# A two-layer decoder on one core: one transpose moved later, one block of copies held back, and wide filler matmuls in place of narrow ones

**Profiler page.** The page is one execution under the profiler, slowest core; times in us unless marked ns, Lnnn a source line. Parts: engine busy times, 40 slices in busy tenths (PEclk is TensorE's granted clock), DMA queues, the critical chain, the costliest instruction groups (busy, mean ns, idle before and its releaser), DMA issues.

```text
span 595.3 us, 9052 instructions
## 1 busy us (share of the span) xinstructions
PE 461.2 (77%) x2784; PEld 373.1 (63%) x2784; DVE 401.5 (67%) x1385; ACT 220.1 (37%) x658; POOL 196.8 (33%) x296
## 2 busy tenths in 40 slices
PE   8978996300034786999999988899998998799980
PEld 7964474200011364989999877787787774699850
DVE  6866889999899955535433385778754556666553
ACT  3638323100006123043443032799983353044300
POOL 6046800400000031356584127301103320477263
PEclk9989998755565998699999999999999997899995
DMA  9611497381000986122121310410008101155623
GB/s 228 143 47 49 43 32 40 85 155 29 9 0 11 344 262 142 36 63 63 54 72 63 98 54 1 123 55 2 1 21 243 56 2 62 45 166 164 128 82 116
DMA packets 49458, 50.43 MB, mean 85 GB/s; under 512 B 14576, under 2 KB 42468, under 8 KB 49188
## 3 DMA queue, kind: packets, MB, share of 16 engines
q1 hardware_dynamic: 40916, 35.01, 26.0%
q0 software_dynamic: 8048, 14.74, 10.4%
q10 hardware_dynamic: 448, 0.11, 0.1%
HBM read 37.48 MB, written 9.32 MB: 79 GB/s over the span
## 4 chain that ended last, share of the span: by engine, by line
PE 50%; DVE 29%; DMA 6%; ACT 5%; issue 4%; POOL 4%; ACTq 1%; SPq 0%; POOLq 0%; DVEq 0%
PE ps L1242 43%; DVE big L1963 8%; PE ps L1245 7%; DVE mtmp L1958 4%; POOL big L945 2%; DVE big L2319 1%; DMA big<-Vc_r 1%; DVE rk L2311 1%; ACT N_r L993 1%; DVE big L2010 1%; DVE big L2011 1%; DVE big L2044 1%; ACT big L963 1%; ACTq L1085 1%; DMA ctxT_r<-normed,source 1%
## 5 line engine op out<-in xcount | busy, mean ns | idle before, releaser
L1242 PE MATMUL ps<-ident 128*128 128x128 f32 (+1 forms) x292 | 61.9, 376 | 74.5 <-DVE big L2002 56.1
L1242 PEld LDWEIGHTS ps<-ident 128*128 128x128 f32 x292 | 44.7, 236 | 82.1 <-DVE big L2002 56.5
L1242 PE MATMUL ps<-ctxT_r,big 128*128 128x128 f32 (+1 forms) x616 | 82.8, 284 | 1.9 <-ACT big L963 1.0
L1242 PEld LDWEIGHTS ps<-ctxT_r,big 128*128 128x128 f32 (+1 forms) x616 | 75.8, 191 | 5.8 <-issue 3.7
L1242 PE MATMUL ps<-big 112*128 112x112 f32 (+7 forms) x466 | 62.8, 311 | 3.7 <-issue 3.4
L1963 DVE TENSOR_TENSOR_SCAN big<-mtmp,big 32x47 f32<-32x47 f32 x248 | 62.6, 287 | 4.4 <-DMA big<-Vc_r 4.3
L963 ACT ACTIVATE big<-ps 112x448 f32<-112x448 f32 (+6 forms) x67 | 39.5, 625 | 53.1 <-PE ps L1245 41.9
L1242 PEld LDWEIGHTS ps<-big 112*128 112x128 f32 (+6 forms) x466 | 52.4, 185 | 7.6 <-issue 4.3
L1245 PE MATMUL ps<-ident,big 112*112 112x112 f32 (+5 forms) x299 | 43.0, 282 | 13.8 <-DVE big L2044 4.4
L963 ACT ACTIVATE ctxT_r<-ps 128x256 f32<-128x256 f32 (+3 forms) x74 | 31.0, 432 | 54.5 <-PE ps L1245 45.4
L1245 PEld LDWEIGHTS ps<-ident,big 112*112 112x112 f32 (+5 forms) x299 | 32.8, 147 | 28.7 <-DVE big L2044 10.2
(11 more groups left out here) (268 smaller groups left out, 904.4 us busy)
## 6 DMA issues: line engine op xcount, KB each, us to landing
big<-in_L_ffn_W SPq DMA_DIRECT2D x16, 512.0 KB, 7.4
routed<-Vc_r SPq DMA_DIRECT2D x29, 128.0 KB, 2.4
ctxT_r<-in_ctx POOLq DMA_DIRECT2D x4, 750.0 KB, 16.0
big<-in_ctx SPq DMA_DIRECT2D x4, 672.0 KB
big<-in_L_ffn_Wg SPq DMA_DIRECT2D x16, 128.0 KB, 2.4
big<-in_L_ffn_Wu SPq DMA_DIRECT2D x16, 128.0 KB, 2.5
big<-in_L_ffn_Wd SPq DMA_DIRECT2D x16, 128.0 KB, 2.5
normed<-N_r SPq DMA_DIRECT2D x2, 896.0 KB, 5.1
```

The lines of the kernel that those rows point to most:

```text
L1242: return nc.tensor.matmul(dst, lhsT, rhs, start=first, stop=last)
```

**Starting point.**

| | us |
|---|---|
| median of 3 timed runs | 600.61 |
| lowest and highest | 600.59, 611.79 |
| the profiled execution's own time | 597.51 |
| its span, first to last instruction | 595.3 |
| PE busy | 461.2 (77%) |
| DVE busy | 401.5 (67%) |
| ACT busy | 220.1 (37%) |
| POOL busy | 196.8 (33%) |

**Reference program.**

```python
x = x + attn(ln(x), Wk, Wq, Wv)                  # layer 0, causal, one head
x = x + align(ctx_1024, ln(x))                   # layer 0, dynamic time warping
x = x + moe0(ln(x), ...)                         # 8 experts, top 2
x = x + attn16(ln(x), ...)                       # layer 1, 16 heads
x = x + cross(ln(x), ctx_1024, ctx_1024, ...)    # layer 1
x = x + moe1(ln(x), ...)                         # 16 experts, top 2, and a shared one

def align(small, large):                         # for each of the 8 batches
    D = sqrt(max(aa + bb - 2 * ab, 0))           # distances, 112 x 375 for x against ctx
    R[i, j] = D[i, j] + min(R[i-1, j], R[i, j-1], R[i-1, j-1])
    # backtrack through R, add the rows of ctx that were met
```

**Change tried.** Four edits. PE turns the second half of the context's squared lengths after `self_values(1)` and not ahead of `ctx_turn(2, 4)`; ACT and DVE follow (ACT moves it out after the second pair of normed x, and moves context blocks 6 and 7 out ahead of the first roots; DVE makes the last four squares after the second pair's norm). SP and POOL wait, ahead of their first copy of block 2, until all copies of block 1 have landed. The 18 narrow fillers ahead of each tile loop become 3 wide ones. And these stand after `load_tiles`, which itself waits for `tile_w`, where the narrow ones stood ahead of that wait.

```diff
-        WARM_ROUTE = (12, 18, 18)
+        WARM_ROUTE = (12, 3, 3)
...
         r_v0 += ring.take(act, act)
-        r_aat += ring.take(act)
         r_ctx += ring.take(act, act)
         r_pt0 += ring.take(dve)
         (turn1[0],) = ring.take(act)
         r_ctx += ring.take(act, act)
         (turn1[1],) = ring.take(act)
         r_pv0 += ring.take(dve, dve)
+        r_aat += ring.take(act)
         r_dist += ring.take(dve, dve)
...
             for b, g, k in MOVES["sp"]:
+                if (b, g, k) == (0, 0, 2):
+                    sp.wait_ge(rows_moved[1], rows_in(1)[0])
+                    sp.wait_ge(pool_rows_moved[1], rows_in(1)[1])
...
             for b, g, k in MOVES["pool"]:
+                if (b, g, k) == (0, G - 1, 2):
+                    pool.wait_ge(rows_moved[1], rows_in(1)[0])
+                    pool.wait_ge(pool_rows_moved[1], rows_in(1)[1])
...
             v_moved(1)
-            norms_turned(1)
             ctx_turned(2, 4)
             pair_turned(turn1[0], 0, scale=-2.0)
             ctx_turned(4, 6)
             pair_turned(turn1[1], 1, scale=-2.0)
+            norms_turned(1)
+            ctx_turned(6, 8)
             inverse_roots(0, 2)
-            ctx_turned(6, 10)
-            ctx_turned(10, 12)
+            ctx_turned(8, 12)
...
             values(1)
-            ctx_norms_turn(1)
             ctx_turn(2, 4)
             weights_turned(1)
             pair_turn(turn1[0], 1, 0)
             ctx_turn(4, 6)
             pair_turn(turn1[1], 1, 1)
             self_values(1)
+            ctx_norms_turn(1)
             distances(0)
...
             filled(last)
-            keep_warm(r_xt0[0], WARM_ROUTE[1])
             pe.wait_ge(s["tile_w_ready"], 1)
             tile_regs = [pe.alloc_register(f"tile_weights{n}") for n in range(NT1)]
             at0 = load_tiles(tile_regs, NT0, E0, WN0)
+            stream_warm(r_xt0[0], WARM_ROUTE[1])
             pe.wait_ge(s["w0e_loaded"], 32 * E0)
...
             sources(r_src, 4, NT1 + NT1 % 2)
-            keep_warm(r_xt[0], WARM_ROUTE[2])
             pe.wait_ge(s["tile_w_ready"], 2)
             at = load_tiles(tile_regs, NT1, E1, WE)
+            stream_warm(r_xt[0], WARM_ROUTE[2])
             pe.wait_ge(s["wxa_loaded"], 48 * (E1 - NF))
...
             ln_norm(1, 0)
+            ln_norm(1, 1)
             ctx_squares(20, BC)
-            ln_norm(1, 1)
             weights_moved(1)
```

**Forecast.** No single engine bounds it: stages follow one another, each its own chain. Gains of 2.4, 1.75 and 0.3 less 2.0 us give 2.45, so 595.1 profiled; with 3.1 carried over, 598.2 us, range 593.8 to 602.6.

**Outcome.** The edit saved 0.54% of the run time.

The changed kernel takes **597.57 us** (median of 20 runs), the kernel before 601.4 (median of 20). The ratio is **0.9946, 95% interval 0.9924 to 0.9968**: 3.2 us faster, between 1.9 and 4.6. The forecast was 598.2, or 2.45 us faster. Its own profiled execution took 596.47 us, only 1.04 less than that of before.

A forecast was written before the change was run, and what follows sets the result against it.

The forecast's parts named there:

- signs of being wrong: Prediction is wrong if the scan waits over 3 us at column 49, or the fillers run at the full clock.
- Edit 1, 2.4 us: Stretch up to the last distances: turning the norms later removes PE's wait for the squares; 2.4 us gained, between 0.9 and 2.9.
- 1.6 us earlier: ACT's first roots: start 1.6 us earlier instead of 1.95, since two context block moves come just ahead of them.
- Rival 4: PE from 30.4 to 38 us: transposes let the clock fall; gain 0.9 instead of 2.4 us, 599.7 us; chance 0.10.
- Edit 2, 1.75 us: Scan: holding block 2 back removes column 17's 2.65 us wait, adds 0.9 at column 49; 1.75 us gained, between -1.75 and 2.65.
- Rival 2: Scan: block 2's copies still take 29.5 us, new wait 4.4 us, a loss of 1.75 us; 601.7 us; chance 0.16.
- Edit 3 in layer 0, 0.3 us: Ahead of layer 0's tile loop: wide fillers behind the loads gain 0.3 us, from 1.0 gained to 2.0 lost.
- PE's sequencer can start it at 245 to 246: Layer 0: PE starts reading the 21 tile numbers then, so fillers start at 247.5 to 248.3, ending at 252.7 to 253.5.
- rival 1: Ahead of the tile loops: fillers at full clock are free; layer 0 gains 2.5 us, layer 1 loses nothing; 594.0; chance 0.12.
- Edit 3 in layer 1, 2.0 us lost: Ahead of layer 1's tile loop: PE waits for `tile_w`, then reads 29 numbers before the fillers; 2.0 us lost, 1.5 to 4.0.
- Rival 3: Both tile loops start at half the clock; layer 0 loses 2.0 us, layer 1 4.0; 602.5 us; chance 0.12.
- all gains together, 8.6 us: Whole kernel: even all gains, 8.6 us, stay under the 12 us that measurement tells from no change.

The follow-up runs named there:

- edit 1 alone: The kernel before with only the later turn of the squared lengths' second half and its ACT and DVE reordering; ratio 0.9955 (0.9882-1.0029).
- edit 3 alone: The kernel before with only three wide fillers behind the loads of the tile numbers, in both layers; ratio 1.0076 (0.997-1.0182).
- wide ahead: The changed kernel with its three wide fillers in each layer moved ahead of the wait for the tile numbers; ratio to the kernel before 0.9917 (0.9873-0.9961).
- edit 2 alone: The kernel before with only the copies of block 2 held back until block 1 has landed; ratio 1.001 (0.9916-1.0103).
- clock kept: The kernel before plus three wide fillers in PE's idle stretch ahead of the turn of the norms' second half; ratio 1.0026 (0.9988-1.0064).

**Why the prediction was right, and where its steps were off.**

The time was forecast at 2.45 us gained and measured at 3.2, inside the range and within 0.8 us. The sum held although two of its four terms were off by more than 1 us in the profiled pair, and a step behind layer 0's loop that it doesn't have cost 2.7 us there. That the number is so near is in part luck; edits 1 and 2 went by the mechanism forecast. One of the prediction's own signs of being wrong was met: the fillers ran at the full clock in layer 0 (2.81 us).

The step from the sum to the median was luck too. The prediction added 3.1 us between the profiled execution and the timed median, without a reason. The changed kernel's profiled execution, 596.47, lies 1.1 us under its median of 597.57, and it was only 1.04 us faster than that of before, not 2.45: one miss made up for the other.

1. **Edit 1, 2.4 us.** Measured 3.55 us from A to C in the profiled pair (17.19 + 20.98 less 14.58 + 20.04). The step that was mis-sized is the start of the roots, "1.6 us earlier": it was 2.6, counted from A. DVE's norm came 0.34 us earlier (33.03) and its copy of the weights with it, at 35.06 instead of the 35.5 that I had worked out; and the 0.35 us that I charged for the moves ahead of the roots were 0.07 (41.81 - 35.78 against 44.11 - 38.15). Of the 2.6, 1.67 are the fall of the clock, which lay on the chain to the roots, and 0.93 the order. The moves' share, 2 x 0.48 = 0.95, came out within 0.01. What the step left out is that the fall is a chance of the execution: against one without it the edit gives 1.9 us in this stretch, and more where the fall, or the one ahead of the last distances, would have come. Rival 4, that transposes don't count for the clock, is not borne out: PE did only transposes from 30.55 to 34.5, but for 0.56 us of idle time, and the clock stayed full; in the kernel before it rose to full at 37 us behind transposes alone. The Trainium skill (TensorE: Matmul & The Clock Gate, "Part 4: PE-mode transpose") says otherwise; the measurement decides.
2. **Edit 2, 1.75 us.** In the profiled pair 2.65 - 0.68 = 1.97, with landings 26.2 us behind the start against a forecast of 26, and 1.9 in the mean of all traces. The mechanism and its price were right. The step took the 2.65 us from one execution; it is 1.70 to 3.17 in the five traces, and in the one with edit 1 alone edit 2 would have had only 1.0 to give. Rival 2 (4.4 us of new wait) didn't occur; its nearest is 2.04 us without edit 1. Block 2's 32 copies took 26.2 us, some 29 GB/s, where SP's issues and one quiet landing would have made 18. By the Trainium skill (DMA: Bandwidth & Descriptors, "Why small descriptors are slow (HBM only)") transfers within SBUF don't suffer from small pieces; this trace again speaks against it, though no run here changes the size of the pieces, so that their size is the reason isn't shown.
3. **Edit 3 in layer 0, 0.3 us.** Measured 2.7 us in the stage, 1.9 in the mean of all traces. The step that failed: "PE's sequencer can start it at 245 to 246, so fillers start at 247.5 to 248.3", 3.7 to 4.5 us after `tile_w`. They start 2.9 us after it in all four traces (241.44 here and, in the run of edit 3 alone, 248.08), since the reading overlaps PE's last matmuls, and the gap was 0.68 and 1.46 us, not 2. In the changed kernel the clock was full besides, so rival 1 came true in this layer; in two of the four it was not, and L0 was still 14.02. But not all of it stays: in all three traces with wide fillers in layer 0 and nothing in the gap behind the loop, that gap was 3.42 or 3.43 us, the clock fell, and G took 17.9 to 18.1 us. I had named no step behind the loop.
4. **Edit 3 in layer 1, 2.0 us lost.** In the pair 2.3 us, of which 1.2 up to the first y copy and 1.1 in the loop; the clock gives no reason for the latter, it is full there in both. The kernel before's 53.50 is the lowest of all traces, so a part of this is luck of one execution; over all, 0.6 to 1.0. Gap (3.6 for "3 to 4"), reading (3.24) and fillers at half the clock (4.64 for "near 5") were as forecast.

Rival 3, the slower side, is what edit 3 alone looks like (1.0076, interval with 1 in it), by another path: the clock falls behind the loop, not at its start. The profiled pair shows only 1.04 us, among other things because the changed kernel's tail behind its last y copy took 32.54 us, where 30.0 to 31.2 is seen in all others; nothing here says why. By the means over all traces the terms would be 1.9 (edit 1, without a fall of the clock), 1.9 (edit 2), 1.9 (layer 0), 2.4 lost in G (18.0 against 15.6) and 0.6 to 1.0 lost in layer 1: an estimate of 2.3 to 2.7 us gained, and more where a fall in the first 60 us is saved, against the measured 3.2 (1.9 to 4.6). The prediction's "all gains together, 8.6 us" isn't the sum of its own tops either (2.9 + 2.65 + 2.5 = 8.05); nothing hangs on it.

What stays open is the gap behind layer 0's loop. It is 3.42 or 3.43 us in five traces, those of the changed kernel, edit 3 alone, wide ahead, edit 2 alone and "clock kept". In the first three, with wide fillers, the clock fell; in the other two, with narrow ones, it didn't. Where the gap was 1.7 to 2.5 us (seven traces) it never fell. The gap's length goes with the landing of the scattered rows, which varies by 1.7 us between executions although SP issues them at the same distance from the loop's end. Whether an earlier loop end makes a long gap likelier, or three traces had bad luck, these runs don't say. With wide fillers in layer 0 and fillers in the gap the same stretch was 2.54 and 1.82 us, so the long gap doesn't always follow them, and whether fillers keep the clock in a long one stays open.

**What to carry to other kernels.**

Before pricing an edit by a stretch at half the clock, ask whether the fall is the kernel's or the execution's; one profile can't tell, the same stage in a second kernel's profile can. A PE gap costs its own length, and in some executions more in the work behind it: 1.67 us behind the one of 3.11, 6.0 behind one of 1.73. So the worst gaps are the ones just ahead of stages that PE sets. Before crediting a filler or an edit with a clock that stayed full, measure the gap that would have been there without it: in both kernels with fillers behind layer 0's loop it was no longer than those that cost nothing in any other trace at that place. And a wait of one execution is a sample: the one at column 17 was 1.70 to 3.17 us in five traces.

**What was not expected of the hardware.**

The same gap had both outcomes: 3.11 us with the clock at 0.52 behind it and 3.12 us with 1.00; 1.73 us with 1.00 (edit 3 alone) and with 16 us at 0.50 (clock kept). The length of a half-clock stretch differs as much: 3.4 us for the first (6.8 in the run of edit 2 alone), 17 for the second. PE's reading of 21 numbers into registers overlapped the matmuls queued ahead of it in part: 2.9 us from the write of the numbers to the first filler, of which PE stood idle for 0.68.
